# Forty of fifty node products moved from ahead of the first edge loop into it, with four one-hot pairs and other set-up moves

**Profile.** One profiled execution on the slowest core, in us unless ns is written; L12 is line 12 of the kernel. 1 busy time (PEld: TensorE's weight loads), 2 busy tenths in 40 slices (PEclk: granted clock), 3 DMA queues, 4 the chain that ended last, 5 costly groups with the idle time before them and its releaser, 6 DMA issues.

```text
span 4578.8 us, 84331 instructions
## 1 busy us (share of the span) xinstructions
PE 3279.3 (72%) x19280; PEld 2202.3 (48%) x19408; DVE 3016.8 (66%) x10939; ACT 1670.1 (36%) x3745; POOL 3123.9 (68%) x3172
## 2 busy tenths in 40 slices
PE   6965566666666666666687778777777777777777
PEld 5923334555555555555575434433433434344445
DVE  8946676767777777777775666666556666666663
ACT  1331114555555555555523222222222222222222
POOL 3017777777777777777723777777777777777773
PEclk7576657888888887877898999999999999999999
DMA  8344446666666655555566312121112121211123
GB/s 284 116 160 160 150 147 216 216 231 211 222 226 214 209 188 183 190 178 195 186 222 147 79 56 58 56 58 56 57 56 57 56 57 57 57 56 57 56 57 109
DMA packets 329784, 612.06 MB, mean 134 GB/s; under 512 B 78098, under 2 KB 185922, under 8 KB 329730
## 3 DMA queue, kind: packets, MB, share of 16 engines
q1 hardware_dynamic: 229010, 399.20, 26.5%
q0 software_dynamic: 100720, 212.29, 14.7%
HBM read 393.11 MB, written 218.09 MB: 133 GB/s over the span
## 4 chain that ended last, share of the span: by engine, by line
POOL 29%; issue 23%; PE 16%; DMA 15%; DVE 10%; ACT 3%; SPq 2%; DVEq 1%; POOLq 0%; ACTq 0%
POOL gmem L605 23%; DMA slots<-msg,sidx 11%; PE bank L1673 6%; POOL slots L690 6%; PE bank L1683 3%; PE bank L1559 3%; DMA gmem<-xtab,gidx 2%; SPq L455 2%; ACT gmem L860 1%; PE bank L1592 1%; DVE same L1259 1%; DVE same L1254 1%; ACT msg L875 1%; DVE rk L1265 1%; DMA arena<-slots 1%
## 5 line engine op out<-in xcount | busy, mean ns | idle before, releaser
L605 POOL DMA_INDIRECT gmem<-xtab,gidx x1568 | 1557.6, 993 | 631.3 <-issue 612.3
L690 POOL DMA_INDIRECT slots<-msg,sidx x1564 | 1522.7, 974 | 642.4 <-issue 435.5
L1220 DVE TENSOR_TENSOR coef_mem<-gmem,st_edge 128x384 f32<-128x384 f32 x392 | 228.5, 583 | 780.5 <-DMA gmem<-xtab,gidx 780.5
L1673 PE MATMUL bank<-arena,gmem 128*128 128x128 f32 x4000 | 636.8, 319 | 29.7 <-DVE gmem L1379 22.9
L1673 PEld LDWEIGHTS bank<-arena,gmem 128*128 128x128 f32 x4000 | 571.8, 225 | 42.4 <-issue 15.5
L1683 PE MATMUL bank<-coef_mem 128*128 128x128 f32 x3136 | 541.2, 328 | 70.3 <-DMA coef_mem<-ytab 59.3
L860 ACT ACTIVATE gmem<-iota,arena 128x128 f32<-128x128 f32 x1560 | 485.4, 391 | 276.8 <-DMA arena<-slots 276.8
L1305 DVE TENSOR_REDUCE dupd<-rk 128x4 f32<-128x200 f32 x393 | 201.0, 511 | 535.0 <-DMA slots<-msg,sidx 521.5
L1683 PEld LDWEIGHTS bank<-coef_mem 128*128 128x128 f32 x3136 | 492.4, 239 | 78.6 <-issue 72.3
L1789 PE MATMUL bank<-coef_mem 128*32 128x256 f32 x3136 | 514.4, 408 | 0.0
L875 ACT COPY msg<-bank 128x512 f32<-128x512 f32 x392 | 227.6, 581 | 783.6 <-PE bank L1683 495.8
(11 more groups left out here) (208 smaller groups left out, 5225.2 us busy)
## 6 DMA issues: line engine op xcount, KB each, us to landing
arena<-slots SPq DMA_DIRECT2D x250, 544.0 KB
arena<-tyb SPq DMA_DIRECT2D x99, 512.0 KB
arena<-dlb SPq DMA_DIRECT2D x99, 512.0 KB
slots<-zero SPq DMA_DIRECT2D x30, 1360.0 KB
coef_mem<-ytab SPq DMA_DIRECT2D x392, 64.0 KB
gmem<-xtab,gidx POOLq DMA_INDIRECT x1568
slots<-msg,sidx POOLq DMA_INDIRECT x1564
slots<-zero SPq DMA_DIRECT2D x1, 13328.0 KB, 38.4
```

The lines of the kernel that those rows point to most:

```text
L605: pool.indirect_dma_start(gat[:, s % slots, i, :], None, tab, IX(ap=gidx[:, s % RING, i:i + 1], axis=0)).then_inc(got[k][s % slots], 16)
L690: pool.indirect_dma_start(slots, IX(ap=sidx[:, q % TPS, i:i + 1], axis=0), msg_out[:, q % TPS, i, :], None).then_inc(sent[q % TPS], 16)
L1220: V.tensor_tensor(vdot[:, :, :, :], gv, unit, ALU.mult).then_inc(own, 1)
L1673: last = T.matmul(bank[4 + k % 2][:, k // 2 * P:(k // 2 + 1) * P], node_hot[:, g % 4, i, :], mbuf[:, k, j, 0:P], start=(j == 0), stop=(j = ...
```

**Timings so far.**

| | before |
|---|---|
| time, median of 3 runs | 4572.26 us (4571.88 to 4575.0) |
| the profiled execution: own time / span | 4580.6 us / 4578.8 us |
| mean granted TensorE clock | 0.854 of full |
| busy share PE / DVE / ACT / POOL | 72% / 66% / 36% / 68% |
| HBM traffic over the span | 133 GB/s |

**Task.**

```python
h = jnp.maximum(_layernorm(x, axis=-1), 0.0)
# _L0_gnn_ref(h, bases, comps, alpha, edge_index, edge_type), row, col = src, dst
deg = jax.ops.segment_sum(ones, row, num_segments=n)
deg_inv = jnp.where(deg > 0, jax.lax.rsqrt(jnp.maximum(deg, 1.0)), 0.0)
norm = deg_inv[row] * deg_inv[col]
h_j = h[col]
c_e = comps[edge_type]
hj_b = c_e[:, :, None] * h_j[:, None, :]
msg = jnp.einsum('ebd,bdf->ef', hj_b, bases)
msg = msg * alpha[edge_type] * norm[:, None]
x = x + jax.ops.segment_sum(msg, row, num_segments=n)
```

```python
h = jnp.maximum(_layernorm(x, axis=-1), 0.0)
emb = _radial_embedding(edge_length)               # edge_length = edge_weight
w = (silu(silu(emb @ mlp_w0 + mlp_b0) @ mlp_w1 + mlp_b1) @ mlp_w2 + mlp_b2).reshape(-1, 4, MUL)
# products of w with the gathered node rows and the unit edge vectors, summed by receiver
x = x + _L1_gnn_ref(h, edge_attr_3, edge_weight, src, dst, 6250, ...)
```

**Modification.** Ten node products are formed ahead of the first loop and forty inside its first five passes, one per step, each stored in that step. The node table's store ring has four buffers instead of five, ScalarE makes the slice copies in place of VectorE, and the fast loop is chosen by a check that has one more condition: that each window lies in tiles already stored. A window waits for the tile produced eight steps before. The 32 loads of the radial inputs are issued after the fifth product pass and the next one rather than ahead of the loop. The degree count has four pairs of one-hot tiles instead of two. GpSimd clears most of the weight tiles that VectorE cleared. The scaling and splitting of the type table moves from behind the flag to the middle of the degree count. Three constant loads are issued after the source list. The other branch (`Else`) does the same forty products before its own loop.

```diff
+HOTS = 4
+YSLOTS = 4
+NODE_PASSES = 5
+FIRST_TILES = NT - NODE_PASSES * RING
+YSENT = [len(range(m, NT, YSLOTS)) for m in range(YSLOTS)] + [0]
...
-        lo_hot = gmem[:, 0:CHUNK * P].bitcast(BF16).rearrange("p (b x t) -> p b x t", b=2, x=P)
         HI0 = CHUNK * P
-        hi_hot = gmem[:, HI0:HI0 + CHUNK * NT].bitcast(BF16).rearrange("p (b x t) -> p b x t", b=2, x=NT)
+        HOT_IN = [gmem, gmem, coef_mem, coef_mem]
+        lo_hot = [m[:, b % 2 * 1024:b % 2 * 1024 + 1024].bitcast(BF16).rearrange("p (x t) -> p x t", x=P) for b, m in enumerate(HOT_IN)]
+        hi_hot = [m[:, HI0 + b % 2 * 400:HI0 + b % 2 * 400 + 400].bitcast(BF16).rearrange("p (x t) -> p x t", x=NT) for b, m in enumerate(HOT_IN)]
...
+        def chunk_runs(eng, n0, n1, body):
+
+            full = (n1 - n0) // HOTS
+            if full:
+                with eng.Fori(0, full) as c:
+                    for i in range(HOTS):
+                        body(c * HOTS, n0 + i)
+            for n in range(n0 + full * HOTS, n1):
+                body(0, n)
...
-            sp.dma_start(iota[:, :], a["c_iota"]).then_inc(ld_const, 16)
-            sp.dma_start(pcol[:, :], a["c_pcol"]).then_inc(ld_const, 16)
-            sp.dma_start(cfix[:, :], a["c_fix"]).then_inc(ld_const, 16)
...
                 if name == "src":
+                    sp.dma_start(iota[:, :], a["c_iota"]).then_inc(ld_const, 16)
+                    sp.dma_start(pcol[:, :], a["c_pcol"]).then_inc(ld_const, 16)
+                    sp.dma_start(cfix[:, :], a["c_fix"]).then_inc(ld_const, 16)
                     sp.dma_start(xn[:, 0:whole, :], a["x"][0:whole * P, :].rearrange("(t p) d -> p t d", p=P)).then_inc(ld_x, 16)
                     sp.dma_start(xn[0:rest, whole, :], a["x"][whole * P:NODES, :]).then_inc(ld_x, 16)
...
-            def tables(tab, w):
-                with sp.Fori(0, NT // (2 * SLOTS)) as t:
-                    for m in range(2 * SLOTS):
-                        sp.wait_ge(node_ev, t * (2 * SLOTS) + (m + 1 + LEAD))
-                        sp.dma_start(tab[bass.ds(t * (2 * SLOTS * P) + m * P, P), :], node_out[:, m % SLOTS, 0:w]).then_inc(st_tab[m % SLOTS], 16)
-            tables(ytab, NB * D)
+            def store_y(t, m):
+
+                sp.wait_ge(node_ev, t + (m + 1 + LEAD))
+                sp.dma_start(ytab[bass.ds(t * P + m * P, P), :], node_out[:, m % YSLOTS, :]).then_inc(st_tab[m % YSLOTS], 16)
+
+            def y_landed(eng, t, m):
+
+                eng.wait_ge(st_tab[m % YSLOTS], t * (16 // YSLOTS) + 16 * (m // YSLOTS + 1 + LEAD))
+            for m in range(FIRST_TILES):
+                store_y(0, m)
...
-            weights(0, EARLY, emb_ld)
-
             def store_row(k, m):
 
                 sp.wait_ge(node_ev, k * DB + (NT + m + 1 + LEAD))
...
             flag = window_flag(sp)
-            for b in range(SLOTS):
-                sp.wait_ge(st_tab[b], 16 * (NT // SLOTS + LEAD))
+            for m in range(FIRST_TILES - YSLOTS, FIRST_TILES):
+                y_landed(sp, 0, m)
             rows = ytab.rearrange("n (b d) -> (n b) d", b=NB)
             with sp.If(flag == 0):
                 F = K["f0"]
 
-                def window(j, q):
-
+                def window(j, q, landed=False):
+
+                    if landed:
+                        y_landed(sp, j * RING, FIRST_TILES + q - 8)
+                        sp.sem_inc(F["let_go"], 1)
                     node = sp.value_load(base_row[0:1, bass.ds(j * RING + q, 1)], min_val=0, max_val=PAD_NODE)
                     sp.wait_ge(F["summed"], steps(j, q - TPS + 1))
                     sp.dma_start(win[:, q % TPS, :], rows[bass.ds(node * NB, P), :]).then_inc(win_in[q % TPS], 16)
...
-                def one_pass(j, back, loads, clears):
+                def one_pass(j, back, loads, clears, stores=range(0), landed=False):
                     for q in range(RING):
-                        window(j, q)
+                        if q in stores:
+                            store_y(j * RING, FIRST_TILES + q - 4)
+                        window(j, q, landed)
...
-                with sp.Fori(0, SC_PASSES) as j:
+                one_pass(0, False, 2, True, range(4, RING))
+                with sp.Fori(1, NODE_PASSES) as j:
+                    one_pass(j, False, 2, True, range(RING), True)
+                one_pass(NODE_PASSES, False, 2, True, range(4), True)
+                for m in range(NT - YSLOTS, NT):
+                    y_landed(sp, 0, m)
+                weights(0, EARLY, emb_ld)
+                with sp.Fori(NODE_PASSES + 1, SC_PASSES) as j:
                     one_pass(j, False, 2, True)
...
             with sp.Else():
+                with sp.Fori(0, NODE_PASSES * RING // YSLOTS) as t:
+                    for m in range(YSLOTS):
+                        store_y(t * YSLOTS, FIRST_TILES + m)
+                for m in range(NT - YSLOTS, NT):
+                    y_landed(sp, 0, m)
+                weights(0, EARLY, emb_ld)
...
+            G_.memset(w_up[:, :], 0.0)
+            G_.memset(w_m0[:, :, :], 0.0)
+            G_.memset(w_m1[:, :], 0.0)
+            G_.memset(w_m2[:, :, :], 0.0)
+            G_.memset(w_o[:, :, :], 0.0)
+            G_.memset(table[:, :], 0.0)
+            G_.memset(alpha[:, :], 0.0)
+            G_.memset(b2_rows[:, :], 0.0)
+            G_.memset(b2_parts[:, :, :], 0.0)
+            G_.memset(zero[:, :], 0.0)
+            G_.memset(tab_b[:, :, :], 0.0)
+            G_.memset(edge[:, :, 5], 0.0)
+            G_.memset(emb[:, (PASSES - 1) * 256:], 0.0)
+            pool.wait_ge(padded, 1)
+            G_.memset(msg[:, :], 0.0).then_inc(padded, 1)
...
+            act.wait_ge(rows_kept, NT + LEAD)
+
+            def row_slice(t, m):
+
+                hold(act)
+                act.wait_ge(node_mm, t + (m - 1 + LEAD))
+                C(hrowT[:, m % 2, :], hT_all[:, bass.ds(t * P + m * P, P)]).then_inc(sliced, 1)
+
+            def y_out(t, m):
+
+                hold(act)
+                act.wait_ge(node_mm, t + (m + 1 + LEAD))
+                act.wait_ge(st_tab[m % YSLOTS], t * (16 // YSLOTS) + 16 * (m // YSLOTS + LEAD))
+                nc.scalar.mul(node_out[:, m % YSLOTS, :], bank[4 + m % 2][:, :], dinv[:, bass.ds(t + m, 1)]).then_inc(node_ev, 1)
+            row_slice(0, 0)
+            row_slice(0, 1)
             roots(dinv[:, :], 2)
             act.wait_ge(scale_done, 2)
-
-            with act.Fori(0, NT // (2 * SLOTS)) as t:
-                for m in range(2 * SLOTS):
-                    hold(act)
-                    act.wait_ge(node_mm, t * (2 * SLOTS) + (m + 1 + LEAD))
-                    act.wait_ge(st_tab[m % SLOTS], t * 32 + 16 * (m // SLOTS + LEAD))
-                    nc.scalar.mul(node_out[:, m % SLOTS, :], bank[4 + m % 2][:, :], dinv[:, bass.ds(t * (2 * SLOTS) + m, 1)]).then_inc(node_ev, 1)
+            for m in range(FIRST_TILES):
+                y_out(0, m)
+                if m + 2 < FIRST_TILES:
+                    row_slice(0, m + 2)
...
-                act.wait_ge(unit_sq, j + 1)
+                act.wait_ge(unit_sq, j + 2)
                 nc.scalar.activation(ulen[:, :], ulen[:, :], ACT.Sqrt).then_inc(unit_root, 1)
...
-                def one_pass(j, back):
+                def one_pass(j, back, nodes=False):
                     for q in range(RING):
                         if q == 4:
                             unit_roots(j)
                         if back and q < 7:
                             bucket_hots(j - SC_PASSES, q)
+                        if nodes:
+                            row_slice(j * RING, FIRST_TILES + q)
                         act.wait_ge(F["summed"], steps(j, q + 1))
                         sent_again(act, j, q)
                         C(msg_out[:, q % TPS, :, 0:D], bank[q % 2][:, :].rearrange("p (i x) -> p i x", i=TPS)).then_inc(F["sum_ok"], 1)
-                one_pass(0, False)
-                with act.Fori(1, SC_PASSES) as j:
+                        if nodes:
+                            y_out(j * RING, FIRST_TILES + q)
+                one_pass(0, False, True)
+                with act.Fori(1, NODE_PASSES) as j:
+                    one_pass(j, False, True)
+                with act.Fori(NODE_PASSES, SC_PASSES) as j:
                     one_pass(j, False)
+                for b in range(YSLOTS):
+                    act.wait_ge(st_tab[b], 16 * (YSENT[b] + LEAD))
                 with act.Fori(SC_PASSES, PASSES) as j:
...
-            V.memset(zero[:, :], 0.0)
-            V.memset(w_up[:, :], 0.0)
...
-            V.memset(msg[:, :], 0.0)
-            V.memset(tab_b[:, :, :], 0.0)
-            V.memset(edge[:, :, 5], 0.0)
-            V.memset(emb[:, (PASSES - 1) * 256:], 0.0).then_inc(padded, 1)
 
...
@@ -1008,6 +1070,7 @@
             V.tensor_copy(arena[:, 0:ids], rows_i[:, 0:ids]).then_inc(rows_ok, 1)
 
             dve.wait_ge(ld_const, 64)
+            dve.wait_ge(padded, 2)
             V.tensor_scalar(tri[:, :], iota[:, :], pcol[:, 0:1], None, ALU.is_gt)
...
```

(183 more changed lines are left out.)

7 lines of the change are left out of this document (2 added, 5 removed).

**Effect.** Run time went down by 1.5%.

| | before | after |
|---|---|---|
| time, median of 4 runs | 4572.73 us (4571.88 to 4575.0) | 4506.67 us (4499.51 to 4511.39) |
| ratio, 95% interval | | 0.9853 [0.9837, 0.9868] |
| profiled execution: own time / span | 4580.6 / 4578.8 us | 4511.39 / 4509.5 us |
| mean granted TensorE clock | 0.854 | 0.857 |

The change makes the kernel 66 us faster. The profiled execution of after is the slowest of its four timed ones, and that of before took 4580.6 us, 5.6 us more than the slowest of its timed ones; so the profiles give stages, and the medians give the gain.

What follows compares the result with a forecast made beforehand. The prediction took the serial set-up and the first loop, paced by GpSimd at five microseconds a step, as what the change acts on. Terms: 62 + 6 - 6 = 62 us saved, forecast 4510 us, range 4494 to 4534.

Steps and rivals of the forecast that it cites:

- the main mechanism: Serial set-up, products' start to first window: ten products remain, check runs beside them; removes 62 us, the loads 11 of it.
- The loop's price: First loop: forty products in forty steps stay near or under five microseconds each; charged 4 us, plus 2 for radial issues.
- the count's gain: Degree count: four pairs and a shorter start give back perhaps 6 us, net of the type table moving in.
- The 0.25 us that it gave a slice on ScalarE: Set-up's ten remaining products: about 1.2 us each, ScalarE making both slice (0.25) and eviction (0.69).
- The feared way to a slower kernel: First loop: low clock and in-order queue make product steps 7 us, giving back 80 us, about 4585 us; slower 0.04.
- the discount: Degree count: of VectorE's 12.9 us wait and a shorter start, perhaps 6 us kept net of the type table.

**Why the prediction came near, and which of its terms were off.**

The forecast was 4510 us (4494 to 4534), and 4506.7 us was measured. The direction and the main mechanism were right; two of its terms were off and one was missing. The loop's price was set 6 us too high and the count's gain 8 us too low, and a loss of 8 us in the second loop was left out. These partly cancelled, so that the sum came within 4 us is in part luck.

**The main cause.** The products, the check of the order and the radial loads stood one after another between the end of the degree count and the first placement, while GpSimd, whose pace sets the first loop, had nothing to do. That stretch fell from 89.0 to 25.1 us. With all fifty products put back ahead of the loop and nothing else undone it was 67.8 us, and the kernel took 4544.5 instead of 4506.7 us: 42.7 us of the 63.9 are the forty products. Putting the 32 radial loads ahead too lengthened it by another 9.7 us, though the median rose by only 2 us. The remaining 11.5 us (89.0 against 77.5) are what else differs there. Most of it is the check, which no longer separates forty products from ten: before, the products stood still for 11.4 us between the two, and all fifty took 65.9 us from the first to the end of the last; with all fifty ahead and the check beside them they took 55.9 us. The old order of the check was not put back alone. The forecast said that 62 us would go between the start of the products and the first window; the stretch was 80.8 and is 16.9 us, so 64 went. (The 0.25 us that it gave a slice on ScalarE stands in no row it names; it took 0.29 us.)

**The loop's price.** The forecast charged 4 us for forty products in the loop and 2 for the radial loads in it. From first to last placement the kernel takes 1997.7 us with them and took 1997.8 us without. This term was over-sized; the price is within the scatter of 3 us. The reason given was right: in the first 192 us of the loop GpSimd issued 151 placements with products (TensorE busy 133.75 us) and 151 in the kernel with all products ahead (110.60 us). The feared way to a slower kernel, loop steps of 7 instead of 5 us at a low TensorE clock, did not occur. The granted clock was 0.73 to 0.80 in the product passes.

**The degree count.** The forecast gave it 6 us; it ends 14.2 us earlier (232.5 to 218.3). Its first product starts 4.5 us earlier (27.8 to 23.3), with the weight tiles cleared by GpSimd and the source list's cast at 9.95 instead of 14.0 us. The four pairs are worth 12.4 us: with two pairs again the count ended at 230.7 us. That leaves 2.7 us for the type table that moved in and whatever else became slower (4.5 + 12.4 - 2.7), a remainder that was not tested by itself. The step that failed was the discount: the forecast took VectorE's 12.9 us of waiting and a shorter start and kept 6 us of them, as if the type table cost 7 us or more. The wait itself was a good measure of the pairs' worth: VectorE waited 14.2 us for TensorE with two pairs and 1.5 us with four, TensorE 25.4 and 17.9 us for VectorE, and the count became 12.4 us shorter. At one and the same clock of 0.50 TensorE did 487 products in 50 us with four pairs and 436 with two.

**The second loop**, which the forecast left out. By the first placement the changed kernel was 78 us ahead; 69 us arrived in the profiled executions and 66 us in the medians. In its profiled execution, the slowest of its four, the second loop took 8.4 us longer (2047.3 against 2038.9), and 6.6 of them lie in one stall: its first window write is queued behind 35 loads, was issued 84.5 instead of 79.0 us after the first gather, and GpSimd then stood still for 11.2 instead of 4.6 us. With the loads spread behind the first eight writes the stall was gone and the changed kernel took 4497.7 us, 9 us less (6 us, each set against the kernel before as timed beside it). The same edit to the kernel before gained nothing (ratio 1.0007 [0.9998, 1.0017]), its stall being replaced by smaller ones.

**What stays open.** Why the 32 loads took 79 to 80 us in the two kernels that have products in the loop and the loads unspread, but 76 us in the three others that issue them in one stretch, was not tried. Why a set-up saving arrives only in part when it is small stays open too. Two pairs instead of four moved the first placement by 12 us but the median by 4 us, and by 9 us with the stall out of the way. The radial loads moved the first placement by 10 and the median by 2 us. Both loops scatter by some microseconds from kernel to kernel, and one profile each does not separate that from a cause.

**What to carry to other kernels.**

Where a serial set-up stands ahead of a loop that one engine paces, move what the first steps don't need into the loop, onto the engines that wait there. Read the price from the pacing engine's issue rate in the passes where the work lands, not from the sum of the work. Then time the stages, from first to last instruction of the pacing engine, as well as the total: here the total hid both that the set-up gained 78 us and that a later queue of loads gave part of it back. With a producer and a consumer of nearly equal cost, two buffers make each wait for the other: here four of them took 12.7 us off the producer's wait and 12.4 us off the stage.

**What the runs showed of the hardware.**

A GpSimd cast of 128x1664 elements took 1.6 us with two pairs of one-hots and 16.3 us with four, at the same place in the program:

```profile
L683 POOL CAST arena<-arena x1: 1567/1567/1567, 28.4 to 28.4; 128x1664 bf16<-128x1664 int32 x1
```

```profile
28.08 16.33 POOL L683 CAST arena<-arena 128x1664 bf16<-128x1664 int32 x1 [18.47 <-DMA arena<-in_edge_type]
```

In that time, with four pairs, VectorE wrote eight one-hot pairs back to back, each `tensor_tensor` in its usual 1.22 or 0.57 us; the last pair ended at 41.1 us, two single-input operations of VectorE followed to 43.0 us, and the cast ended 1.4 us after those, at 44.4 us. With two pairs VectorE pauses for TensorE after every second pair. The cast began just before such a pause, and there VectorE was the one held up: its next instruction took 2.23 instead of 1.22 us.

```profile
28.77 2.23 DVE L1092 TENSOR_TENSOR gmem<-coef_mem,digits 128x2048 bf16<-128x2048 bf16 x1 [0.34 <-PE bank L1617]
```

The slow cast cost the kernel nothing that the trace shows, since GpSimd's next cast followed at once at 44.4 us and GpSimd then waited 13.4 us for ScalarE. The Trainium skill, "SBUF — State Buffer", section "Who interferes with whom", says that a VectorE instruction with two SBUF inputs contends with a GpSimd instruction that reads SBUF, and that the port pair they share is an exclusive lock. The trace agrees: with four pairs GpSimd's cast took 16.3 us while VectorE kept its durations, and with two pairs the cast took 1.6 us while VectorE's instruction took 1 us longer.

The other surprise is TensorE's clock at the start of the count. Between 21 and 50 us the granted clock was 1.00 (2.4 GHz) with two pairs, where TensorE paused for 0.26 to 1.29 us after every two chunks, and 0.53, near the lower level of 1.2 GHz, with four, where it ran without a pause from 23.3 to 42.9 us. It still did 226 products in that stretch against 211. The first row is that of two pairs.

```profile
21.00:50.00 29.00, 24.30 (x211) 22.52 (x212) 26.84 (x47) 2.71 (x3) 3.86 (x2) 1.00 0.63 176
```

```profile
21.00:50.00 29.00, 26.38 (x226) 25.15 (x226) 28.35 (x63) 5.81 (x7) 17.85 (x2) 0.53 0.61 171
```
